# Layer norm of the chunks on GpSimd instead of ScalarE, in the interleaved section of a macaron block

**Trace summary.** The page is one execution under the profiler, slowest core; times in us unless marked ns, Lnnn a source line. Parts: engine busy times, 40 slices in busy tenths (PEclk is TensorE's granted clock), DMA queues, the critical chain, the costliest instruction groups (busy, mean ns, idle before and its releaser), DMA issues.

```text
span 1472.8 us, 27370 instructions
## 1 busy us (share of the span) xinstructions
PE 1128.5 (77%) x9028; PEld 658.9 (45%) x9029; DVE 982.5 (67%) x2377; ACT 723.8 (49%) x1197; POOL 695.3 (47%) x822
## 2 busy tenths in 40 slices
PE   3108892799999996307992789998998888999898
PEld 2006661466666653205662334444543444445443
DVE  6605444788888884614442777878878777888775
ACT  2303322355555553203331567666676676766664
POOL 5552344233333334471334455645655455555554
PEclk9999995799999996557996899999999999999999
DMA  9236002000000000123002433333434333333444
GB/s 216 96 114 112 22 25 68 1 2 0 0 0 0 0 1 1 38 76 83 24 25 74 108 109 103 107 98 97 116 102 104 100 100 100 112 112 109 116 131 102
DMA packets 89014, 106.92 MB, mean 73 GB/s; under 512 B 13902, under 2 KB 52560, under 8 KB 88284
## 3 DMA queue, kind: packets, MB, share of 16 engines
q1 hardware_dynamic: 84316, 96.29, 24.4%
q0 software_dynamic: 4608, 9.48, 1.9%
HBM read 87.82 MB, written 17.90 MB: 72 GB/s over the span
## 4 chain that ended last, share of the span: by engine, by line
PE 37%; issue 24%; DVE 15%; POOL 14%; ACT 8%; DMA 2%; POOLq 0%; DVEq 0%; SPq 0%; ACTq 0%
POOL sorted_x L528 5%; POOL R L1675 5%; PE PS L1119 4%; PE PS L1121 4%; PE PS L1120 4%; DVE R L1241 3%; PE PS L635 2%; DVE PS L1229 2%; PE PS L623 2%; PE PS L619 2%; PE PS L1133 2%; PE PS L1131 2%; PE PS L1132 2%; POOL carrier L1672 2%; ACT L1165 2%
## 5 line engine op out<-in xcount | busy, mean ns | idle before, releaser
L1182 POOL TENSOR_TENSOR R<-R 128x512 f16<-128x512 f32 x256 | 297.6, 1163 | 272.4 <-ACT R L1168 271.9
L1229 DVE SCALAR_TENSOR_TENSOR PS<-PS,R 128x512 f32<-128x512 f32 x256 | 177.4, 693 | 125.0 <-ACT R L1165 96.6
L1168 ACT ACTIVATE R<-R 128x512 f16<-128x512 f32 x256 | 160.3, 626 | 95.0 <-DVE R L1241 94.1
L1165 ACT ACTIVATE R<-PS 128x512 f32<-128x512 f32 x256 | 151.9, 593 | 70.5 <-PE PS L1121 69.4
L1241 DVE TENSOR_TENSOR R<-PS,R 128x512 f32<-128x512 f32 x256 | 175.0, 684 | 3.5
L550 POOL DMA_INDIRECT tokens_y<-R,target x80 | 80.9, 1011 | 141.2 <-ACT R L705 122.2
L1119 PE MATMUL PS<-XH,wg_hi 128*128 128x512 f16 x256 | 98.6, 385 | 54.1 <-DVE R L1241 53.5
L1493 ACT ACTIVATE R<-PS 128x768 f32<-128x768 f32 x128 | 103.6, 809 | 52.5 <-PE PS L1376 50.6
L1672 POOL TENSOR_TENSOR carrier<-minus_half 128x1 f32<-128x1 f32 x128 | 25.7, 201 | 209.9 <-ACT R L1493 209.9
L698 ACT ACTIVATE R<-PS 128x512 f32<-128x512 f32 x80 | 47.8, 597 | 126.7 <-PE PS L625 83.0
L608 PE MATMUL PS<-ident,R 128*128 128x128 f16 x80 | 16.3, 242 | 122.2 <-DMA R<-sorted_x 119.2
(11 more groups left out here) (293 smaller groups left out, 3094.5 us busy)
## 6 DMA issues: line engine op xcount, KB each, us to landing
R<-routed SPq DMA_DIRECT2D x512, 128.0 KB, 3.0
sorted_x<-zeros SPq DMA_DIRECT2D x20, 258.0 KB, 10.0
R<-sorted_x SPq DMA_DIRECT2D x10, 516.0 KB, 6.8
R<-in_w SPq DMA_DIRECT2D x2, 2048.0 KB, 9.3
R<-tokens_y SPq DMA_DIRECT2D x8, 512.0 KB, 6.2
X<-in_x SPq DMA_DIRECT2D x4, 512.0 KB, 4.9
out<-X SPq DMA_DIRECT2D x8, 256.0 KB, 3.2
tokens_y<-R,target POOLq DMA_INDIRECT x80, 2.2
```

What stands on the lines that cost most here:

```text
L1165: act.activation(gate[:, u % 2, :], PS[:, u % 2, :], ACT.Silu, scale=INV_A).then_inc(S("f1_act"), 1)
L1168: act.activation(h_hi[:, (u - 1) % H_BUF, :], t2[:, (u - 1) % 2, :], ACT.Copy).then_inc(S("f1_hi"), 1)
L1182: g.tensor_tensor(h_lo[:, u % H_BUF, :], t2[:, u % 2, :], h_hi[:, u % H_BUF, :], ALU.subtract).then_inc(S("f1_lo"), 1)
L1229: v.scalar_tensor_tensor(PS[:, 2 + b, :], PS[:, 2 + b, :], INV_A, gate[:, b, :], ALU.mult, ALU.mult)\
```

**Starting point.**

| | before |
|---|---|
| time, median of 3 runs | 1476.63 us (1475.01 to 1477.3) |
| profiled execution | 1474.51 us, span 1472.8 us |
| mean granted TensorE clock | 0.927 |
| busy over the span: PE / DVE / ACT / POOL | 77% / 67% / 49% / 47% |
| chain that ended last: PE / issue / DVE / POOL / ACT | 37% / 24% / 15% / 14% / 8% |

**Computes.**

```python
def _layernorm(x, axis=-1, eps=1e-05):
    m = jnp.mean(x, axis=axis, keepdims=True)
    v = jnp.var(x, axis=axis, keepdims=True)
    return (x - m) / jnp.sqrt(v + eps)
...
x = x + 0.5 * _L1_ffn_ref(_layernorm(x, axis=-1), ...)
x = x + _L1_attn_ref(_layernorm(x, axis=-1), ...)
x = x + 0.5 * _L1_ffn_ref(_layernorm(x, axis=-1), ...)
```

**Change tried.**

`norm_pool` takes the place of `norm_act`. For two tiles at a time GpSimd multiplies X by rstd, broadcast along the row, and in a second operation adds nmr (minus mean times rstd) in the same way. In the passes the two products stand at o = -5 and the two additions at o = -4 (the activations stood at -4 and -3); in the attention the products stand at r = 4 and the additions at r = 5 (before: 5 and 6). A new semaphore, pool_link, orders the GpSimd operations that read what GpSimd wrote; the scaling of X uses it as well, in place of f1_xscaled.

```diff
--- before.py
+++ after.py
@@ -781,6 +781,16 @@
         def chunk_tiles(c, a=0, b=CHUNK_T):
             return slice(c * CHUNK_T + a, c * CHUNK_T + b)
 
+        pool_marks = {}
+
+        def pool_mark(key, ins):
+
+            pool_marks[key] = len(pool_marks) + 1
+            ins.then_inc(S("pool_link"), 1)
+
+        def pool_settled(g, key):
+            g.wait_ge(S("pool_link"), pool_marks[key])
+
         marks = {}
 
         def mark(thread, ins):
@@ -821,11 +831,11 @@
             g.wait_ge(S("ln_ve"), LN_DONE + p + 1)
             g.tensor_tensor(rstd[:, sl], ve[:, sl], minus_half[:, sl], ALU.pow).then_inc(S("ln_rstd"), 1)
 
-        def norm_act(act, dst, c, a):
-            for k in (a, a + 1):
-                i = c * CHUNK_T + k
-                ins = act.activation(dst[:, k, :], X[:, i, :], ACT.Identity, bias=nmr[:, i:i + 1], scale=rstd[:, i:i + 1])
-            return ins
+        def norm_pool(g, dst, c, a, add):
+            sl, half = chunk_tiles(c, a, a + 2), slice(a, a + 2)
+            if add:
+                return g.tensor_tensor(dst[:, half, :], dst[:, half, :], nmr[:, sl].unsqueeze(2).broadcast_to([P, 2, P]), ALU.add)
+            return g.tensor_tensor(dst[:, half, :], X[:, sl, :], rstd[:, sl].unsqueeze(2).broadcast_to([P, 2, P]), ALU.mult)
 
         def pre_dve_a(v, p, o):
             c = PASSES[p][0]
@@ -920,13 +930,7 @@
 
         def pre_act(act, p, o):
             c = PASSES[p][0]
-            if o in (-4, -3):
-                act.wait_ge(S("f1_nmr"), p + 1)
-                if p > 1:
-
-                    act.wait_ge(S("p1_xT"), XH_DONE + p - 1)
-                norm_act(act, xn[:, p % 2], c, 2 * (o + 4)).then_inc(S("p1_xn"), 1)
-            elif o == -1:
+            if o == -1:
                 act.wait_ge(S("p1_xT"), XH_DONE + p + 1)
                 act.activation(XH[:, cols(c)], PS[:, MISC, :], ACT.Copy).then_inc(S("p1_xh"), 1)
             elif o == 3:
@@ -972,13 +976,25 @@
             c = PASSES[p][0]
             if o == -7 and p:
                 pre_rstd_pool(g, p)
+            elif o == -5:
+                g.wait_ge(S("f1_nmr"), p + 1)
+                if p > 1:
+
+                    g.wait_ge(S("p1_xT"), XH_DONE + p - 1)
+                pool_mark(("xn", p, 0), norm_pool(g, xn[:, p % 2], c, 0, False))
+                pool_mark(("xn", p, 1), norm_pool(g, xn[:, p % 2], c, 2, False))
+            elif o == -4:
+                pool_settled(g, ("xn", p, 0))
+                norm_pool(g, xn[:, p % 2], c, 0, True).then_inc(S("p1_xn"), 1)
+                pool_settled(g, ("xn", p, 1))
+                norm_pool(g, xn[:, p % 2], c, 2, True).then_inc(S("p1_xn"), 1)
             elif o in (12, 13):
                 g.wait_ge(S("f1_xm"), p + 1)
                 sl = chunk_tiles(c, 2 * (o - 12), 2 * (o - 11))
-                g.tensor_tensor(X[:, sl, :], X[:, sl, :], x_mul[:, sl].unsqueeze(2).broadcast_to([P, 2, P]), ALU.mult)\
-                 .then_inc(S("f1_xscaled"), 1)
+                pool_mark(("x", p, o), g.tensor_tensor(X[:, sl, :], X[:, sl, :], x_mul[:, sl].unsqueeze(2).broadcast_to([P, 2, P]),
+                                                       ALU.mult))
             elif o in (14, 15):
-                g.wait_ge(S("f1_xscaled"), 2 * p + o - 13)
+                pool_settled(g, ("x", p, o - 2))
                 sl = chunk_tiles(c, 2 * (o - 14), 2 * (o - 13))
                 g.tensor_tensor(X[:, sl, :], X[:, sl, :], x_add[:, sl].unsqueeze(2).broadcast_to([P, 2, P]), ALU.add)\
                  .then_inc(S("f1_xadded"), 1)
@@ -1032,10 +1048,7 @@
                 v.tensor_tensor(xc, PS[:, LA_B, :].rearrange("p (k d) -> p k d", d=P), xc, ALU.add).then_inc(S("la_x"), 1)
 
         def la_act(act, j, r):
-            if r in (5, 6):
-                act.wait_ge(S("la_nmr"), j + 1)
-                norm_act(act, xnL, j, 2 * (r - 5)).then_inc(S("la_xn"), 1)
-            elif r == 8:
+            if r == 8:
                 act.wait_ge(S("la_xT_ps"), j + 1)
                 act.activation(xT, PS[:, LA_A, :], ACT.Copy).then_inc(S("la_xT"), 1)
             elif r == 11:
@@ -1095,6 +1108,15 @@
                 sl = chunk_tiles(j)
                 g.wait_ge(S("la_ve"), j + 1)
                 g.tensor_tensor(rstd[:, sl], ve[:, sl], minus_half[:, sl], ALU.pow).then_inc(S("la_rstd"), 1)
+            elif r == 4:
+                g.wait_ge(S("la_nmr"), j + 1)
+                pool_mark(("la", j, 0), norm_pool(g, xnL, j, 0, False))
+                pool_mark(("la", j, 1), norm_pool(g, xnL, j, 2, False))
+            elif r == 5:
+                pool_settled(g, ("la", j, 0))
+                norm_pool(g, xnL, j, 0, True).then_inc(S("la_xn"), 1)
+                pool_settled(g, ("la", j, 1))
+                norm_pool(g, xnL, j, 2, True).then_inc(S("la_xn"), 1)
             elif r in (8, 9):
                 g.wait_ge(S("la_xn"), 2 * j + 2)
                 sl = chunk_tiles(j, 2 * (r - 8), 2 * (r - 7))
```

**Forecast.** TensorE was taken as nearest to a bound, waiting 53.5 us for VectorE's second product. First chunk 5.3 + holds 3 - relief 6 = 2.3 us, with late subtractions about 3 us: 1479.6 us, range 1470 to 1488 us.

**After the run.** New time over old: 1.005, so close to no change.

| | before | after |
|---|---|---|
| time, median | 1475.01 us (1472.09 to 1477.3, 7 runs) | 1482.61 us (1479.56 to 1486.34, 7 runs) |
| ratio, 95% interval | | 1.005 (1.0035 to 1.0065) |
| span of the profiled execution | 1472.8 us | 1480.1 us |
| mean granted TensorE clock | 0.927 | 0.929 |

What follows compares the result with a forecast made beforehand.

Steps and rivals of the forecast that it cites:

- direction: Whole kernel: slower by about 3 us; chances 0.47 slower by over 0.2%, 0.27 within 0.2%, 0.26 faster by over 0.2%.
- main term: Before the first unit: the first chunk's norm waits behind three GpSimd additions, moving TensorE's transposes and all behind by 5.3 us.
- Relief by the 96 activations taken from ScalarE: Interleaved section: activations delay Silu, mostly absorbed before TensorE needs it; removal credited with about 6 of 53.5 us.
- The strongest rival: Units: Silu delays count fully wherever VectorE waits, some 16 us return, holds stay small, 1468 us; no separate chance given.
- the 46 us forecast: ScalarE: removing 96 activations of 0.48 us takes away 46 us of busy time.
- More operations held on VectorE: Small VectorE operations starting beside a GpSimd product are held until it ends; more GpSimd work, charged 3 us.
- the subtraction is rarely wanted at once: Units: added GpSimd operations, about 0.61 us each, nearly fit beside the 1.16 us subtraction, which can usually wait.
- vague weight of under 1 us: Units: some weight for late GpSimd subtractions, raising the sum from 2.3 us to about 3 us.

**Why the prediction was right in its direction and its main term, and short in the sum.**

The main cause of the measured loss is the first chunk. GpSimd, which takes its program in order, normalises it only after three additions of the expert stage (6.9 us) that ScalarE's version did not have to await. Counted from the first of the four additions, the first chunk's transposes start after 14.85 us instead of 9.74 us, with nothing running that could cover it. With only this chunk on GpSimd the kernel took 1479.26 us against 1474.67 us of before beside it, a ratio of 1.0035; with only this chunk put back on ScalarE, the changed kernel went from 1482.61 us to 1477.32 us (ratios 1.0050 and 1.0026 to the kernel before). With the same four GpSimd operations moved ahead of the three additions it took 1477.44 us (1.0018): it was the place in the program, and not the speed of the engine.

Point by point. Offsets are the start of a unit's Silu, counted from the first of the four additions, less the same in the kernel before:

- The first chunk was forecast to cost 5.3 us. The transposes moved by 5.11 us, and the offset at the first unit by 5.16 us. This step was right. At the end of the section less is left, 4.6 us with this chunk alone on GpSimd and 4.2 us as the difference that putting it back made; the medians of these two runs give 4.6 and 5.3 us, the ratios 5.2 and 3.5 us.
- The second chunk's norm was not in the sum. It runs before the first unit as well: with the first chunk on ScalarE and the second on GpSimd, the first unit starts 0.57 us late.
- The changed kernel got 1.17 us back within its first four units, where TensorE's clock rose earlier: 4 of its 512-column matmuls ran slow (over 0.5 us), against 12 in the kernel before. The sum had no such term.
- Relief by the 96 activations taken from ScalarE was credited with 6 us of TensorE's 53.5 us of waiting for VectorE. This step failed. That wait is 52.5 us in the changed kernel, and ScalarE's Silu waited longer for TensorE instead (83.0 us against 67.7 us). With the norms of passes 1 to 15 on GpSimd and the others on ScalarE, the offset falls by 0.66 us from the first unit to the last, a stretch in which 56 of the 96 activations are gone (passes 2 to 15). Around a pass's norm Silu starts 0.5 us sooner in that run, and two units later the offset is what it was: the delay by these activations had lain in slack that the units made up by themselves. The strongest rival, that such delays count in full and some 16 us come back, fails by the same numbers. ScalarE's busy time fell by 31.8 us, less than the 46 us forecast.
- More operations held on VectorE were charged with 3 us. Such holds exist (nmr 2.31 us beside an addition, 0.16 us without one), and one of them took 1.5 us on the way to the first unit when GpSimd's norm was moved ahead of the additions. But in sum VectorE's busy time hardly grew: 982.8 us against 982.5 us. What the holds in the units cost on the path was not measured by itself.
- That the subtraction is rarely wanted at once failed in a few places. Where a pass's norm, the attention's norm and the scaling of X fall into the same units, GpSimd runs without a gap, the subtraction is late, and VectorE's second product waits up to 1.9 us for a buffer, 11.6 us in all. Putting the attention's norms back on ScalarE as well took the kernel from 1477.32 us to 1474.43 us, 2.9 us, and 2.13 us in the traces, and the three steps of the offset in the units, of 0.80, 1.00 and 1.27 us, went. That the steps came through the late subtractions rests on their place, as the waits lie in the same units; a wait of 1.5 us that was left made no step, so not every such wait counts. The prediction had only a vague weight of under 1 us for it.

By the traces: 5.73 us at the first unit, less 1.17 us by the earlier clock, plus about 2.1 us for the attention's norms with their late subtractions, less about 0.7 us of relief, make some 6.0 us; 6.23 us are read at the last unit. The medians say 7.6 us with an interval of 5.2 to 9.6 us by the ratio.

The forecast of 3 us more was short because 5.3 us of relief did not come and the late subtractions and the second chunk took about 2 us more than allowed; the 3 us charged for holds, for which no loss was found, and the earlier clock made up for part of it. Without that charge the sum would have come out near no change, so the forecast sign owes something to luck. The forecast time of 1479.6 us was helped further by its starting point, 1476.63 us, where seven runs of the kernel before gave 1475.01 us.

**What to carry to other kernels.**

An operation that moves to another engine also takes that engine's place in line: look at what stands ahead of it in that engine's program, above all at the start of a stage, where nothing covers the wait. Taking work from an engine that the bottleneck awaits only at times gave little here, about 0.7 us for 56 of the 96 activations; look whether that engine's next wait is for the bottleneck itself, since here that wait grew by 15.3 us while the bottleneck's own wait fell by 1.0 us. And count an engine's load over the units where several periodic jobs coincide, not over the mean unit: GpSimd was busy 51% of the span and yet late in two or three units at a time.

**What the runs showed of the hardware.**

TensorE's clock rose after a different number of matmuls from run to run of these kernels. In the kernel before, the first twelve 512-column matmuls took 0.61 to 0.63 us each, and then 0.38 us; in the changed kernel only four took 0.63 us, the next 0.43 us. The windows, columns: us, busy us (count) of each engine, granted clock, DMA share, GB/s; before, and after:

```profile
816.00:824.00 8.00, 7.95 (x35) 3.58 (x36) 3.68 (x7) 4.35 (x8) 1.50 (x2) 0.62 0.70 142
```

```profile
823.00:831.00 8.00, 7.68 (x42) 3.77 (x43) 5.03 (x9) 5.42 (x8) 3.59 (x5) 0.84 0.60 152
```

Granted clocks of 0.50 and 1.00 are 1.2 and 2.4 GHz; 0.62 and 0.84 are mixtures of the two. In both kernels the first unit's matmuls follow the second chunk's transposes at once (816.05 and 822.83 us), but TensorE had been idle before these for 2.21 us and for 2.78 us. The offset of the changed kernel fell from 5.73 us to 4.56 us within four units.

The experiments' traces count the same way. Slow is a 512-column matmul of over 0.5 us at the start of the units; given back is the fall of the offset from unit 0 to unit 4, in us:

```
kernel                                  slow  idle before transposes  given back
before                                    12                    2.21          --
after                                      4                    2.78        1.17
first chunk on ScalarE                    12                    2.78        0.05
only first on GpSimd                       9                    2.21        0.59
first chunk early                          5                    2.78        1.17
attention on ScalarE                      12                    2.78        0.06
```

The kernels with the first chunk on ScalarE had 12 slow matmuls, those with it on GpSimd 9, 5 and 4. The idle time just before the transposes does not decide it: with 2.78 us there were 12, 5 and 4. Nor does a late start: the kernel with the first chunk early, whose first unit came only 0.68 us late, had 5. What is given back goes with it: 1.17 us with 4 and with 5 slow matmuls, 0.59 us with 9, and 0.06 us at most with 12. What decides their number stays open, and each line is one execution.
